# A graph layer in one kernel: the second norm's turned rows are stored and read again by the node features

## The chip, the cores and the metric

The kernel runs on one core of a Trainium2 chip. The metric is device time in microseconds, the median of three runs: 1165.52 us, from 1165.36 to 1166.9. The profile is one further execution, of 1165.6 us, and its span from the first to the last instruction is 1163.6 us.

## The reference, cut to what matters

N = 1250 nodes with 1024 values each. The rows are normalised (xn), and xn goes into two branches: a graph branch, which multiplies it by W, and a mixer, whose first step normalises it a second time before a gain and a shift.

```python
xn = _layernorm(x, axis=-1)
# graph branch
h = xn @ W
al = h @ a_l; ar = h @ a_r
e = exp(-leaky_relu(al[src] + ar[dst], negative_slope=0.1))
h_prime = segment_sum(e[:, None] * h[dst], src) / (segment_sum(e, src)[:, None] + 1e-5)
gnn = elu(h_prime)
# mixer branch
x2 = layer_norm(xn) * ln1_g + ln1_b      # the second norm
q, k, v = x2 @ wq + bq, x2 @ wk + bk, x2 @ wv + bv
# 16 heads: cos and sin of (q @ proj) and (k @ proj), linear attention, @ wo + bo
# then norm, two matrices with relu, the sum of the branches, and a ternary gated layer
```

The mean of xn is nearly zero, and its second norm differs from it by one factor for each row: z = xn * rstd2, where rstd2 = (var2 + eps) ** -0.5.

## The kernel before, in words

All products are made of three matmuls: each operand is split into a high part (a copy in the type that TensorE reads fast, fp32r) and a low part (what the copy lost), and high*low, low*high and high*high are summed. ScalarE (ACT) makes the high parts, VectorE (DVE) or GpSimd (POOL) the low ones. The order of each engine's work is written out by hand, semaphores tie the engines together, and a stage ends with a barrier. The 1250 rows are 10 tiles (NT) of 125 rows (T); K8 = 8 blocks of 128 columns. The stages:

- `count_and_second_norm` (to about 134 us). DVE writes one-hot matrices of the edges and PE multiplies them, window by window (20 windows), into a table of edge counts. ACT copies each window's counts out (`keep_counts`) and SP stores them. Between the windows, by the tables TURNED and LOWS, ACT normalises row tiles twice in one step (`normalise`, with ln_scale and ln_shift), PE turns a pair of tiles (`transposes(u)`, four of eight column blocks for each u), ACT applies gain and shift from PSUM (`affine(u)`: four ACTIVATEs of 250 columns and a high copy of 1000), and DVE makes the low part (`keep_lo(u)`, L535). A DVE instruction that waits holds up the one-hots behind it.
- `linear_attention_and_node_features` (134 to 710 us). A loop over 7 pairs of heads, and then the last pair, mixed with the graph branch's first product. For each node tile i: SP loads x, ACT normalises it once (`normalise(i)`, L1397), PE turns it in eight transposes (`transposes(i)`, L1867), ACT and DVE make high and low of the turned tile (`keep_xt_hi`, L1415; `keep_xt_lo`, L1629), PE multiplies by W (`first_products` and `products`, L1873, 48 matmuls a tile), ACT keeps the high part of h (`keep_h_hi`, L1420), and DVE the low part and two dot products (`keep_h`, L1635 and L1640), after which the PSUM banks are free. Next to this the feed-forward's weights pass through in 12 pieces of 512 KB, twice: first ACT sums their magnitudes (L1403), then, once PE has added up the sums, DVE makes ternary weights of them (`ternary_piece`, three instructions), PE turns these (`turn(n)`, L1922, three in each of the products 6 to 9), ACT keeps the turned piece (`keep_turned`, L1409) and SP stores it (`store_piece`, L1228). There are two slots for pieces in and two for turned pieces out: the piece after next is loaded when a piece is done, and `keep_turned(n)` waits until piece n-2 has been stored. PE makes `turn(n)` only when piece n-1 is kept. SP works through one list of loads and stores in order.
- `attend_over_edges` (from 710 us), `project_attention` and the rest. They read h and the turned ternary weights.

Around the change, the x tiles come through two slots: tile i+2 is loaded when tile i has been transposed.

## Time and profile before

| | us |
|---|---|
| median of three runs | 1165.52 |
| the profiled execution | 1165.6 |
| its span | 1163.6 |
| PE busy in the span | 1123.3 |
| DVE, ACT, POOL busy | 741.8, 693.1, 341.4 |

The profile's page gives for each engine the time in which it executed. PE is TensorE's matmuls and PEld its weight loads, which overlap them. In a timeline a row is a start, a duration, the engine, the line, the output and its inputs, with the idle time before it and what ended that in brackets. Durations of PE overlap: two matmuls that start 0.23 us apart show 0.39 us each, so the pace of PE is read from starts.

### The profile page before, as it was taken

To read this page: it belongs to the slowest core of one execution; us is meant where nothing else is said; L and a number is where in the kernel's file an instruction comes from. 1 tells how busy PE (TensorE), PEld (TensorE's weight loads), DVE (VectorE), ACT (ScalarE), POOL (GpSimd) and SP (SyncE) were. 2 spreads that over 40 slices of the span, in tenths; PEclk is the share of its full clock that TensorE was granted. 3 is DMA by queue.
4 is the path that set the end of the run, shared out by engine and by line. 5 is a ranking of instruction groups with operands and counts; after the bars stand their busy time and mean duration, and the time that the engine had idled before them with its cause. 6 is when DMAs were issued, how large, how long until landed. Compare 5 with 4: busy or idle time off the path is not lost. (4 is left out here: it accounts for less than half of the span.)

```text
span 1163.6 us, 19136 instructions
## 1 busy us (share of the span) xinstructions
PE 1123.3 (97%) x6636; PEld 998.3 (86%) x6636; DVE 741.8 (64%) x1294; ACT 693.1 (60%) x1031; POOL 341.4 (29%) x321
## 2 busy tenths in 40 slices
PE   6899999999999999999899999999999999999997
PEld 3568899999999999999778778999987887887784
DVE  7998656665656565656774777877758323555646
ACT  7765487777777777777875344333345433564554
POOL 4400142424141414141122110577707340211100
PEclk9999999999999999999999999999999999999999
DMA  9001400202020202020537467444365314412103
GB/s 237 25 23 38 118 1 1 76 3 73 8 68 14 62 16 60 20 56 23 179 126 238 137 211 194 88 93 92 93 220 144 89 53 154 134 36 71 37 1 106
DMA packets 73892, 99.46 MB, mean 85 GB/s; under 512 B 27560, under 2 KB 54984, under 8 KB 73325
## 3 DMA queue, kind: packets, MB, share of 16 engines
q1 hardware_dynamic: 70378, 86.11, 26.5%
q0 software_dynamic: 3456, 12.58, 3.5%
q8 instruction: 35, 0.57, 0.2%
q14 instruction: 23, 0.19, 0.1%
HBM read 77.04 MB, written 21.63 MB: 85 GB/s over the span
## 5 line engine op out<-in xcount | busy, mean ns | idle before, releaser
L1276 POOL TENSOR_TENSOR cos_sin_lo<-cos_sin,cos_sin_hi 125x1024 fp32r<-125x1024 f32 (+1 forms) x40 | 95.7, 2392 | 221.8 <-ACT cos_sin_hi L1378 221.8
L1769 PE MATMUL rows_in_psum<-x,mix_hi_q 128*128 128x416 f32 (+1 forms) x384 | 104.0, 352 | 0.0
L1873 PE MATMUL rows_in_psum<-x,xt_hi 128*125 128x512 f32 x320 | 100.4, 395 | 0.0
L984 PE MATMUL rows_in_psum<-h_hi,a_lo 125*125 125x342 f32 x300 | 96.0, 320 | 1.9 <-PEq L1037 1.0
L984 PE MATMUL rows_in_psum<-h_hi,a_hi 125*125 125x342 f32 x300 | 95.7, 319 | 0.0
L984 PE MATMUL rows_in_psum<-h_lo,a_hi 125*125 125x342 f32 x300 | 95.7, 319 | 0.0
L1769 PE MATMUL rows_in_psum<-x,mix_hi_k 128*128 128x416 f32 (+1 forms) x340 | 92.0, 352 | 0.0
L1769 PE MATMUL rows_in_psum<-x,mix_hi_v 128*128 128x416 f32 (+1 forms) x336 | 91.3, 353 | 0.0
L675 PE MATMUL rows_in_psum<-hot_s,hot_k 125*125 125x314 bf16 x396 | 80.5, 325 | 8.7 <-DVE hot_k L568 7.5
L1378 ACT ACTIVATE cos_sin_hi<-cos_sin 125x1024 fp32r<-125x1024 f32 (+1 forms) x80 | 83.6, 1045 | 7.3 <-PE rows_in_psum L1851 5.5
L675 PEld LDWEIGHTS rows_in_psum<-hot_s,hot_k 125*125 125x125 bf16 x396 | 46.2, 142 | 40.7 <-DVE hot_k L568 39.3
L566 DVE TENSOR_SCALAR hot_s<-iota_s,ends 125x628 bf16<-125x628 f16 x198 | 75.7, 382 | 7.3 <-PE rows_in_psum L675 3.4
L1601 DVE TENSOR_SCALAR whole_turns<-rows_in_psum 125x512 f32<-125x512 f32 (+1 forms) x80 | 54.5, 682 | 39.1 <-PE rows_in_psum L1821 36.9
L2267 PE MATMUL rows_in_psum<-wo_rest,at_hi 128*125 128x512 f32 x280 | 76.7, 394 | 0.9 <-DVE wo_rest L127 0.9
L1363 ACT ACTIVATE cos_sin<-part_turn 125x512 f32<-125x512 f32 (+1 forms) x80 | 49.9, 624 | 44.4 <-DVE part_turn L1603 43.5
L1769 PEld LDWEIGHTS rows_in_psum<-x,mix_hi_q 128*128 128x128 f32 x384 | 72.1, 188 | 0.7
L1873 PEld LDWEIGHTS rows_in_psum<-x,xt_hi 128*125 128x125 f32 x320 | 59.4, 186 | 13.8
L1873 PE MATMUL rows_in_psum<-x,xt_lo 128*125 128x512 f32 x160 | 65.5, 410 | 5.6 <-DVE x L1611 5.5
L1769 PE MATMUL rows_in_psum<-x,mix_lo_q 128*128 128x416 f32 (+1 forms) x192 | 67.7, 353 | 0.3 <-DVE xt_lo L1629 0.3
L1607 DVE TENSOR_TENSOR cos_sin_lo<-cos_sin,cos_sin_hi 128x1000 fp32r<-128x1000 f32 (+1 forms) x40 | 63.2, 1579 | 7.6 <-ACT cos_sin_hi L1378 7.1
L1769 PEld LDWEIGHTS rows_in_psum<-x,mix_hi_k 128*128 128x128 f32 x340 | 63.9, 188 | 0.6
L2267 PEld LDWEIGHTS rows_in_psum<-wo_rest,at_hi 128*125 128x125 f32 x280 | 51.7, 185 | 14.5 <-DVE wo_rest L127 1.8
(344 smaller groups left out, 3106.1 us busy)
## 6 DMA issues: line engine op xcount, KB each, us to landing
x_in<-in_x_dram SPq DMA_DIRECT2D x31, 448.0 KB
attn_dram<-attn_t SPq DMA_DIRECT2D x8, 625.0 KB, 4.1
at_in<-attn_dram SPq DMA_DIRECT2D x10, 500.0 KB, 4.6
x_in<-gnn_dram SPq DMA_DIRECT2D x10, 448.0 KB
mix_in_v<-in_L_mix_wv_dram SPq DMA_DIRECT2D x8, 512.0 KB, 6.2
mix_in_k<-in_L_mix_wk_dram SPq DMA_DIRECT2D x8, 512.0 KB, 4.8
mix_in_q<-in_L_mix_wq_dram SPq DMA_DIRECT2D x8, 512.0 KB, 7.0
f_in<-in_L_ffn_w_gate_dram POOLq DMA_DIRECT2D x8, 512.0 KB, 4.4
```

The source lines that it names most:

```text
L566: dve.tensor_scalar(hot_s[:, slot, :], iota_s[:], ends[:, at, 0:1].rearrange("p a b -> p (a b)"), None, ALU.is_equal)
L675: last = pe.matmul(p_cnt[0:T, t % TURNS, n, 0:w], hot_k[:, slot, 0:T], hot_s[:, slot, a:a + w], start=start, stop=False)
L984: last = pe.matmul(p_o[0:T, i % 2, n, 0:H_COLS], stationary(left, i, d), right[:, d, cols], start=(d == 0 and m == 0), stop=(d == NT - 1 a ...
L1276: pool.tensor_tensor(full(cs_lo, k), full(cs, k), f32(full(cs_hi, k)), ALU.subtract).then_inc(s_cslo[0], 1)
L1363: act.activation(step_view(cs, k, 1), rows(part, k), ACT.Sin, scale=TWO_PI)
L1378: act.activation(full(cs_hi, k), full(cs, k), ACT.Copy).then_inc(s_cshi, 1)
L1601: dve.tensor_scalar(flat(whole, k), flat(p_p, k), MAGIC, -MAGIC, ALU.add, ALU.add).then_inc(s_whole, 1)
L1607: dve.tensor_tensor(full(cs_lo, k), full(cs, k), f32(full(cs_hi, k)), ALU.subtract).then_inc(s_cslo[1], 1)
L1769: last = pe.matmul(p_w[:, n, 0:w], left[which][:, k, :], right[:, k, a:a + w], start=(k == 0 and m == 0), stop=(k == K8 - 1 and m == 2))
L1873: last = pe.matmul(p_h(i)[:, n, :], left[i % 2][:, k, :], right[:, k, n * 512:(n + 1) * 512], start=(k == 0 and m == 0), stop=(k == K8 - 1 ...
L2267: last = pe.matmul(p_o[i % 2][0:T, n, :], left[i % 2][:, k, :], right[:, n * 512:(n + 1) * 512], start=(k == 0 and m == 0), stop=(k == K8 ...
```

## The change

In the counting stage, ACT copies the turned tiles 2 to 9 (z, before gain and shift) from PSUM to SBUF, one copy of 128 x 1000 for each u from 2 to 9, ahead of the affine steps, and SP stores each copy to a new DRAM tensor. In node features the tiles 2 to 9 are loaded from there, already turned: their normalise on ACT and their transposes on PE are gone, `keep_xt_hi` and `keep_xt_lo` read SBUF. Tiles 0 and 1 stay as they were. As z carries the factor rstd2, h is multiplied by h_scale = (var2 + eps) * rstd2 when its parts are kept. A tile's slot is now free when its low part has been made, so SP's loads wait for `keep_xt_lo` where they waited for the transposes.

```diff
@@ -94,6 +96,14 @@
 
     def load_x(self, sp, i, slot):
         self.move(sp, self.x_in[:, slot, :], self.x_tiles[bass.ds(i, 1)].rearrange("a p n -> p (a n)"), self.x_loaded[slot])
+
+    def load_z(self, sp, i, slot):
+        for ks in (slice(0, K8 // 2), slice(K8 // 2, K8)):
+            sp.dma_start(self.z_of(slot)[:, ks, :], self.z_dram.rearrange("(k p) t -> p k t", p=128)[:, ks, i * T:(i + 1) * T]
+                         ).then_inc(self.x_loaded[slot], 16)
+
+    def z_of(self, slot):
+        return self.z_in[:, slot, 0:K8 * T].rearrange("p (k t) -> p k t", k=K8)
 
     def wait_x(self, engine, i, slot):
 
@@ -167,6 +177,8 @@
 
 
         xr = [over_hi.put(f"x_rows{i}", [T, D], F32)[:] for i in range(NT - 2)] + [core.attn_t[0:T, 0:D], core.x_in[:, 1, :]]
+        over_first_rows = core.late_hi()
+        z_out = [over_first_rows.put(f"z_out{n}", [128, K8 // 2, 2 * T], F32) for n in range(2)]
         k_hi, k_lo = core.k_hi, core.k_lo
         over_x2 = core.x2_first()
         over_values_t = core.early_lo()
@@ -277,6 +290,8 @@
                 11: ((V1, 0, 4),), 12: ((V1, 4, 8),), 13: ((V2, 0, 3),), 14: ((V2, 3, 6),), 15: ((V2, 6, 8),), 16: ((K1, 0, 3),),
                 17: ((K1, 3, 6),), 18: ((K1, 6, 8),), 19: ((K2, 0, K2_PART),)}
         ENDED = {15: V2}
+        FIRST_STORED = 2
+        STORES = {2: 2, 3: 3, 4: 4, 6: 5, 7: 6, 9: 7, 10: 8, 11: 9}
         DONE_AT = {V0: 1, K0: 2, V1: 3, V2: 4, K1: 5}
         KEYS_KEPT = 12
         VALUES_LOW, KEYS_LOW = 3, 7
@@ -300,6 +315,14 @@
             for t in range(WINDOWS):
                 sp.wait_ge(s_kept, t + 1)
                 core.move(sp, core.counts_of_keys[t * T:(t + 1) * T, :], kept(t), s_cst[t % 2])
+                if t in STORES:
+                    u = STORES[t]
+                    ks, cols = part_of_x2(u)
+                    sp.wait_ge(s_zout, u - FIRST_STORED + 1)
+                    sp.dma_start(core.z_dram.rearrange("(k p) t -> p k t", p=128)[:, ks.start:ks.stop, cols], z_out[u % 2][:]
+                                 ).then_inc(core.z_stored[u % 2], 16)
+            for n in range(2):
+                sp.wait_ge(core.z_stored[n], 16 * (NT - FIRST_STORED) // 2)
 
         @block.gpsimd
         def _(pool):
@@ -359,14 +382,18 @@
                 inverse_root(at + 15, cols, var2, core.rstd2)
                 pool.tensor_tensor(core.ln_scale[:, cols], rstd, rstd2, ALU.mult).then_inc(s_rstd, 1)
                 pool.tensor_tensor(core.ln_shift[:, cols], core.xn_shift[:, cols], rstd2, ALU.mult).then_inc(s_rstd, 1)
+                pool.tensor_tensor(core.h_scale[:, cols], var2[:, cols], rstd2, ALU.mult).then_inc(s_rstd, 1)
 
             factors(0, 0, FIRST_TILES)
             factors(RSTD_STEPS, FIRST_TILES, NT)
+            pool.wait_ge(s_rstd, 2 * RSTD_STEPS)
...
@@ -398,8 +425,13 @@
                 if u >= 2:
                     act.wait_ge(s_lo, u - 1)
                 ks, cols = part_of_x2(u)
+                if u >= FIRST_STORED:
+                    act.wait_ge(s_t, 2 * u + 2)
+                    if u >= FIRST_STORED + 2:
+                        act.wait_ge(core.z_stored[u % 2], 16 * ((u - FIRST_STORED) // 2))
+                    act.activation(z_out[u % 2][:].rearrange("p (a k) t -> p a (k t)", a=2), p_x2(u)[:, :, 0:4 * T], ACT.Copy).then_inc(s_zout, 1)
                 for n, k in enumerate(ks):
-                    if n % 2 == 0:
+                    if u < FIRST_STORED and n % 2 == 0:
                         act.wait_ge(s_t, 2 * u + n // 2 + 1)
                     g = core.cols[:, COLUMN_AT["L0_mix_ln1_g"].start + k:COLUMN_AT["L0_mix_ln1_g"].start + k + 1]
                     b = core.cols[:, COLUMN_AT["L0_mix_ln1_b"].start + k:COLUMN_AT["L0_mix_ln1_b"].start + k + 1]
...
@@ -838,7 +870,7 @@
 
         @block.scalar
         def _(act):
-            act.activation(h_hi[:, NT - 1:NT, 0:D], last_h, ACT.Copy).then_inc(s_hhi9, 1)
+            act.activation(h_hi[:, NT - 1:NT, 0:D], last_h, ACT.Identity, scale=core.h_scale[:, NT - 1:NT]).then_inc(s_hhi9, 1)
...
@@ -1245,13 +1278,16 @@
                 load_w(k)
             lows_done(sp, 4)
             core.move(sp, a_lr, inp["L0_gnn_a"].to_broadcast([T, 2 * D]), s_a)
-            sp.wait_ge(s_xt, 3)
-            core.load_x(sp, 4, 0)
+            sp.wait_ge(s_tlo, 3)
+            core.load_z(sp, 4, 0)
             store(LAST_PAIR)
             for i in range(4, NT + 3):
                 if 4 < i < NT + 2:
-                    sp.wait_ge(s_xt, i - 1)
-                    core.load_x(sp, i % NT, i % 2)
+                    sp.wait_ge(s_tlo, i - 1)
+                    if i < NT:
+                        core.load_z(sp, i, i % 2)
+                    else:
+                        core.load_x(sp, i % NT, i % 2)
                 if i == NT + 2:
 
                     sp.wait_ge(s_tern, 2 * PIECES)
@@ -1409,15 +1445,18 @@
                 act.activation(turned[:, n % 2, :].rearrange("p (b t) -> p b t", b=8), p_wt[:], ACT.Copy).then_inc(s_wk, 1)
 
             def keep_xt_hi(i):
-                act.wait_ge(s_xt, i + 1)
-                if i >= 2:
+                if i < 2:
+                    act.wait_ge(s_xt, i + 1)
+                    act.activation(xt_hi[i][:].rearrange("p (a k) t -> p a (k t)", a=2), p_xt(i)[:, :, 0:4 * T],
+                                   ACT.Copy).then_inc(s_thi, 1)
+                else:
+                    core.wait_x(act, i, i % 2)
                     act.wait_ge(s_h, i - 1)
-                act.activation(xt_hi[i % 2][:].rearrange("p (a k) t -> p a (k t)", a=2), p_xt(i)[:, :, 0:4 * T],
-                               ACT.Copy).then_inc(s_thi, 1)
+                    act.activation(xt_hi[i % 2][:], core.z_of(i % 2), ACT.Copy).then_inc(s_thi, 1)
 
             def keep_h_hi(i):
                 act.wait_ge(s_h, i + 1)
-                act.activation(h_hi[:, i:i + 1, 0:D], p_h(i), ACT.Copy).then_inc(s_hhi, 1)
+                act.activation(h_hi[:, i:i + 1, 0:D], p_h(i), ACT.Identity, scale=core.h_scale[:, i:i + 1]).then_inc(s_hhi, 1)
 
             keep_v(0, 0)
             keep_run(KEY, 0, 1)
@@ -1521,23 +1559,18 @@
             magnitudes(0, 1)
             keep_attention(j, 3)
             keep_h_hi(1)
-            normalise(3)
             magnitudes(2, 3)
             keep_attention(j, 4)
             keep_xt_hi(3)
             magnitudes(4, 5)
-            normalise(4)
             keep_h_hi(2)
             magnitudes(6, 7)
             keep_xt_hi(4)
-            normalise(5)
             magnitudes(8, 9)
             keep_h_hi(3)
             magnitudes(10, 11)
             for i in range(5, NT):
                 keep_xt_hi(i)
-                if i + 1 < NT:
-                    normalise(i + 1)
                 for n in TERNARY_AT.get(i - 2, ()):
                     keep_turned(n)
                 keep_h_hi(i - 1)
@@ -1626,19 +1659,23 @@
 
             def keep_xt_lo(i):
                 dve.wait_ge(s_thi, i + 1)
-                dve.tensor_tensor(xt_lo[i % 2][:].rearrange("p (a k) t -> p a (k t)", a=2), p_xt(i)[:, :, 0:4 * T],
-                                  f32(xt_hi[i % 2][:]).rearrange("p (a k) t -> p a (k t)", a=2),
-                                  ALU.subtract).then_inc(s_tlo, 1)
+                if i < 2:
+                    dve.tensor_tensor(xt_lo[i][:].rearrange("p (a k) t -> p a (k t)", a=2), p_xt(i)[:, :, 0:4 * T],
+                                      f32(xt_hi[i][:]).rearrange("p (a k) t -> p a (k t)", a=2),
+                                      ALU.subtract).then_inc(s_tlo, 1)
+                else:
+                    dve.tensor_tensor(xt_lo[i % 2][:], core.z_of(i % 2), f32(xt_hi[i % 2][:]), ALU.subtract).then_inc(s_tlo, 1)
 
             def keep_h(i):
                 dve.wait_ge(s_hhi, i + 1)
-                dve.tensor_tensor(h_lo[:, i:i + 1, 0:D].rearrange("p a (b n) -> p (a b) n", b=2), p_h(i),
-                                  f32(h_hi[:, i:i + 1, 0:D]).rearrange("p a (b n) -> p (a b) n", b=2), ALU.subtract)
+                scale = core.h_scale[:, i:i + 1]
+                dve.scalar_tensor_tensor(h_lo[:, i:i + 1, 0:D].rearrange("p a (b n) -> p (a b) n", b=2), p_h(i), scale,
+                                         f32(h_hi[:, i:i + 1, 0:D]).rearrange("p a (b n) -> p (a b) n", b=2), ALU.mult, ALU.subtract)
                 for n, dot in enumerate((core.al, core.ar)):
 
                     dve.wait_ge(s_dot, 2 * i + n)
                     last = dve.scalar_tensor_tensor(
-                        junk[:], p_h(i), 1.0, a_lr[:, n * D:(n + 1) * D].rearrange("p (b n) -> p b n", b=2),
+                        junk[:], p_h(i), scale, a_lr[:, n * D:(n + 1) * D].rearrange("p (b n) -> p b n", b=2),
                         ALU.mult, ALU.mult, accum_out=dot[:, i:i + 1])
                     last.then_inc(s_dot, 1)
                 dve.wait_ge(s_dot, 2 * i + 2)
@@ -1996,17 +2031,13 @@
             query_phases(j, 9)
             first_products(1, range(0, half))
             attend(j, 7)
-            transposes(2)
             first_products(1, range(half, K8))
             attend(j, 8)
             first_products(2, range(0, half))
             attend(j, 9)
-            transposes(3)
             first_products(2, range(half, K8))
             for i in range(3, NT):
-                if i + 1 < NT:
-                    transposes(i + 1)
-                else:
+                if i + 1 == NT:
                     pe.wait_ge(s_sc, 1)
                     pe.matmul(p_al0, core.al[:, 0:1].to_broadcast([T, T]), core.ident[0:T, 0:T], start=True, stop=True).then_inc(s_al0, 1)
                 products(i)
```

How it stands on the engines. The first place is ACT in the counting stage, at window 9 (keep_counts, then affine(7)), before:

```order
L389 ACTIVATE x_in<-rows_in_psum 125x314 [waits counts_stored1,window_counted]
L389 ACTIVATE x_in<-rows_in_psum 125x311
L406 ACTIVATE x_rows<-rows_in_psum,columns 128x250 [waits z4_transposed,x2_lo_ready]
L406 ACTIVATE x_rows<-rows_in_psum,columns 128x250
L406 ACTIVATE x_rows<-rows_in_psum,columns 128x250 [waits z4_transposed]
L406 ACTIVATE x_rows<-rows_in_psum,columns 128x250
L411 ACTIVATE x<-x_rows 128x4x250 [waits x2_ready]
```

and in the changed kernel, where z_out is the copy that is stored:

```order
L416 ACTIVATE x_in<-rows_in_psum 125x314 [waits counts_stored1,window_counted]
L416 ACTIVATE x_in<-rows_in_psum 125x311
L432 ACTIVATE z_out_76<-rows_in_psum 128x1000 [waits z_stored1,z4_transposed,x2_lo_ready]
L438 ACTIVATE x_rows<-rows_in_psum,columns 128x250 x4
L443 ACTIVATE x<-x_rows 128x4x250 [waits x2_ready]
L416 ACTIVATE x_in<-rows_in_psum 125x314 [waits counts_stored0,window_counted]
L416 ACTIVATE x_in<-rows_in_psum 125x311
```

One instruction is added ahead of the four affine ones, and it waits for both banks of the transposes and for the store that used the slot before.

The second place is PE at the start of product 6, after the last matmuls of product 5, before (ident,x_in are the transposes of tile 7, ident_b,ternary_out is a turn):

```order
L1873 MATMUL rows_in_psum<-x,xt_hi_4607 125x512 x2
L1867 MATMUL rows_in_psum<-ident,x_in 128x125 [waits xt_lo_ready,xn_ready]
L1867 MATMUL rows_in_psum<-ident,x_in 128x125 x7
L1873 MATMUL rows_in_psum<-x,xt_lo_4606 125x512 [waits h_psum_free,xt_lo_ready]
L1873 MATMUL rows_in_psum<-x,xt_hi_4605 125x512 x2
L1922 MATMUL rows_in_psum<-ident_b,ternary_out 128x128 [waits ternary_transposed_kept,ternary_step,ident_b_ready]
```

and in the changed kernel:

```order
L1908 MATMUL rows_in_psum<-x,xt_hi_4639 125x512 x2
L1908 MATMUL rows_in_psum<-x,xt_lo_4638 125x512 [waits h_psum_free,xt_lo_ready]
L1908 MATMUL rows_in_psum<-x,xt_hi_4637 125x512 x2
L1957 MATMUL rows_in_psum<-ident_b,ternary_out 128x128 [waits ternary_transposed_kept,ternary_step,ident_b_ready]
L1957 MATMUL rows_in_psum<-ident_b,ternary_out 128x128 x7
```

The eight transposes are gone, and nothing else has moved.

The third place is SP in node features, the end of the x loads among the stores of turned pieces, before:

```order
L92 DMA x_in<-in_x_dram 112x1024 [waits xn_transposed]
L93 DMA x_in<-in_x_dram 13x1024
L1228 DMA ternary_dram<-ternary_turned 128x1024 [waits ternary_transposed_kept] x3
L92 DMA x_in<-in_x_dram 112x1024 [waits xn_transposed]
L93 DMA x_in<-in_x_dram 13x1024
L1228 DMA ternary_dram<-ternary_turned 128x1024 [waits ternary_transposed_kept] x3
L92 DMA x_in<-in_x_dram 112x1024 [waits xn_transposed]
L93 DMA x_in<-in_x_dram 13x1024
L1228 DMA ternary_dram<-ternary_turned 128x1024 [waits ternary_transposed_kept] x3
```

and in the changed kernel:

```order
L102 DMA z_in<-z_dram 128x4x125 [waits xt_lo_ready]
L102 DMA z_in<-z_dram 128x4x125
L1261 DMA ternary_dram<-ternary_turned 128x1024 [waits ternary_transposed_kept] x3
L94 DMA x_in<-in_x_dram 112x1024 [waits xt_lo_ready]
L95 DMA x_in<-in_x_dram 13x1024
L1261 DMA ternary_dram<-ternary_turned 128x1024 [waits ternary_transposed_kept] x3
L94 DMA x_in<-in_x_dram 112x1024 [waits xt_lo_ready]
L95 DMA x_in<-in_x_dram 13x1024
L1261 DMA ternary_dram<-ternary_turned 128x1024 [waits ternary_transposed_kept] x3
```

The stores stand behind the same loads as before, but those loads now wait for the low part on DVE (xt_lo_ready).

## Rows read from the trace of the kernel before

**Rows 1.** The page, busy time of each engine (share of the span), instructions.
```profile
PE 1123.3 (97%) x6636; PEld 998.3 (86%) x6636; DVE 741.8 (64%) x1294; ACT 693.1 (60%) x1031; POOL 341.4 (29%) x321
```

**Rows 2.** Stretches: span, busy of PE, PEld, DVE, ACT, POOL; clock, DMA share, GB/s.
```profile
24.00:134.00 110.00, 104.16 (x609) 76.57 (x607) 96.60 (x362) 68.39 (x121) 14.55 (x40) 0.98 0.15 42
590.00:709.90 119.90, 119.73 (x638) 95.95 (x636) 78.93 (x112) 62.32 (x81) 16.66 (x28) 1.00 0.55 170
```

**Rows 3.** Timeline, PE, node features: start, duration, line, output<-inputs, count.
```profile
643.20 0.63 PE L1873 MATMUL rows_in_psum<-x,xt_hi 128*125 128x512 f32 x2
643.67 1.02 PE L1867 MATMUL rows_in_psum<-ident,x_in 125*128 125x125 f32 x8
644.44 0.47 PE L1873 MATMUL rows_in_psum<-x,xt_lo 128*125 128x512 f32 x1
644.75 0.62 PE L1873 MATMUL rows_in_psum<-x,xt_hi 128*125 128x512 f32 x2
...
709.11 0.63 PE L1873 MATMUL rows_in_psum<-x,xt_hi 128*125 128x512 f32 x2
710.74 0.40 PE L984 MATMUL rows_in_psum<-h_hi,a_lo 125*125 125x342 f32 x1 [1.00 <-PEq L1037]
```

**Rows 4.** Timeline, DVE, node features (in brackets: idle before it, releaser).
```profile
644.92 1.23 DVE L1635 TENSOR_TENSOR h_lo<-rows_in_psum,h_hi 125x1024 fp32r<-125x1024 f32 x1 [2.55 <-ACT h_hi L1420]
...
685.53 0.75 DVE L1654 TENSOR_SCALAR below<-f_in,w_scale 128x1024 bf16<-128x1024 f32 x1 [3.50 <-DMA f_in<-in_L_ffn_w_down_dram]
...
691.37 1.20 DVE L1629 TENSOR_TENSOR xt_lo<-rows_in_psum,xt_hi 128x1000 fp32r<-128x1000 f32 x1 [0.15 <-DVE dot_junk L1640]
...
709.02 0.81 DVE L1758 TENSOR_TENSOR a_lo<-z,a_hi 125x625 fp32r<-125x625 f32 x1 [0.80 <-ACT a_hi L1552]
```

**Rows 5.** Tile f_in: who waited for it (us, times), and its landing.
```profile
  DVE below L1654: 10.2, 4
...
DMA to landing us min/median/max: 3.7/4.6/7.0
```

**Rows 6.** Groups by form, ACT: count, busy us and mean ns, idle before.
```profile
L1415 ACT ACTIVATE xt_hi<-rows_in_psum 128x1000 fp32r<-128x1000 f32 x10 | 10.0, 998 | 0.1
L1340 ACT ACTIVATE k_hi<-rows_in_psum,columns 128x416 fp32r<-128x416 f32 x16 | 9.7, 609 | 8.2 <-PE rows_in_psum L1769 8.0
L1420 ACT ACTIVATE h_hi<-rows_in_psum 125x1024 fp32r<-125x1024 f32 x9 | 9.2, 1024 | 18.6 <-PE rows_in_psum L1873 18.6
```

**Rows 7.** Timeline, SP's queue, node features, window 684 to 687.
```profile
684.54 0.40 SPq L93 DMA_DIRECT2D x_in<-in_x_dram  x1
686.38 0.34 SPq L1228 DMA_DIRECT2D ternary_dram<-ternary_turned  x1
```

**Rows 8.** DMA issues, window 590 to 720: count, size, us to landing.
```profile
ternary_dram<-ternary_turned SPq DMA_DIRECT2D x12, 256.0 KB, 3.8
```

**Rows 9.** Timeline, PE, first turn within the last product.
```profile
697.60 0.62 PE L1922 MATMUL rows_in_psum<-ident_b,ternary_out 128*128 128x128 bf16 x8
```

**Rows 10.** Timeline, ACT, counting stage.
```profile
79.32 0.76 ACT L389 ACTIVATE x_in<-rows_in_psum 125x314 uint16<-125x314 f32 x2 [2.29 <-PE rows_in_psum L692]
...
99.89 1.04 ACT L411 ACTIVATE x<-x_rows 128x1000 fp32r<-128x1000 f32 x1
```

**Rows 11.** Timeline, DVE, counting stage.
```profile
95.54 1.20 DVE L535 TENSOR_TENSOR x<-x_rows,x 128x1000 fp32r<-128x1000 f32 x1 [1.33 <-ACT x L411]
...
105.17 1.20 DVE L535 TENSOR_TENSOR x<-x_rows,x 128x1000 fp32r<-128x1000 f32 x1 [0.27 <-ACT x L411]
...
108.50 0.26 DVE L568 TENSOR_SCALAR hot_k<-iota_k,ends 125x125 bf16<-125x125 f16 x1
```

**Rows 12.** Timeline, PE, counting stage, window 13.
```profile
108.56 1.78 PE L675 MATMUL rows_in_psum<-hot_s,hot_k 125*125 125x314 bf16 x12
```

**Rows 13.** DMA queue, 898.5 to 905.4, one at_in tile alone: packets, MB, share.
```profile
q1 hardware_dynamic: 1040, 0.51, 28.3%
```

**Rows 14.** DMA queue, 905.4 to 911.4, one x tile alone.
```profile
q1 hardware_dynamic: 154, 0.51, 26.3%
```

32 lines of the change are left out of this document (19 added, 13 removed).

## The prediction

> **What bounds the kernel now.** First the page's busy line: PE works 1123.3 of 1163.6 us [rows 1], so whatever leaves PE should shorten the kernel unless another engine ends a stage with it. Second the stretches where the change acts [rows 2]. In the counting stage (24 to 134 us) PE is busy 104.16 of 110.0 us and DVE 96.60: there PE waits for one-hots now and then. In node features (590 to 709.9) PE is busy 119.73 of 119.9 us, which looks like the best place to take PE work away. Third, the end of that stage. PE's last product starts at 709.11 and ends near 709.58 (two matmuls at a pace of 0.23 us) [rows 3]. DVE's last instruction starts at 709.02 and takes 0.81: it ends at 709.83 [rows 4]. The next stage starts at 710.74, after a barrier [rows 3]. PE and DVE therefore end within 0.3 us of each other, and only what both give up is gained. DVE's chain is filled with waits of its own: four waits for the piece tile f_in, 10.2 us in all [rows 5].
>
> The profiled execution took 1165.6 us around its span of 1163.6; the median shown is 1165.52. I work against 1165.6 and take 0.1 off at the end.
>
> **What goes on PE.** A group of eight transposes stands 0.77 us ahead of what follows it (643.67 to 644.44), and the high matmuls behind it come 0.31 later where the usual pace is 0.23, so 0.85 us a group [rows 3]. Eight groups are 6.8 us. That is the upper bound of the gain. The eight normalise steps of ACT hide already: ACT works 62 of 120 us there [rows 2] and waits 18.6 us for the h products [rows 6].
>
> **What DVE lets through.** DVE's chain begins after `keep_h_hi(4)`: at 644.92 it had waited 2.55 us for it [rows 4], and that copy waits for the end of product 4 on PE. Ahead of this stand four removed groups (tiles 2 to 5; the group at 643.67 is tile 6's), so DVE's chain starts 4 x 0.85 = 3.4 us earlier. From there on it need not wait for PE: each product is one `keep_h`, one `keep_xt_lo` and three ternary pieces with one wait for a landing. The longest of these waits, 3.50 us, ends at 685.53 [rows 4]. None of the four is for PE, so DVE does not follow PE further. The four waits depend on when a slot of f_in was given back, on DVE itself, and move with it. `keep_h_hi` gets a scale: an ACTIVATE with a column operand over 416 elements takes 609 ns [rows 6], against about 406 at the 0.98 ns an element of the plain copies (998 ns for 1000, 1024 for 1024) [rows 6], so 0.2 us more. DVE's end moves by 3.4 - 0.2 = 3.2 us. `keep_xt_hi` and `keep_xt_lo` read SBUF where they read PSUM; bound: 0.05 us either way on each, which I count as nothing.
>
> **What SP lets through.** The order shows that SP's stores 0, 3 and 6 of turned pieces stand behind loads which used to wait for transposes on PE and now wait for the low part on DVE. Take store 6. It is behind the load of x tile 1, issued at 684.54, and went out at 686.38 [rows 7]. Now that load waits for `keep_xt_lo(9)`, which ended at 691.37 + 1.20 = 692.57 [rows 4], and 3.2 us earlier in the changed kernel: 689.4. The load's issue takes SP some 0.8 us, the store lands 3.8 us later [rows 8], at 694.0. `keep_turned(8)` waits for this and takes 1.0 us, and `turn(9)` waits for `keep_turned(8)`: it starts at about 695.2. It started at 697.60 [rows 9]; by PE's own work alone it would start 6.8 us earlier, at 690.8. The same thing at `turn(3)` and `turn(6)` costs about 1.6 and 1.0 us by the same arithmetic. PE thus runs into these waits up to what DVE allows. From `turn(9)` to PE's end there were 709.58 - 697.60 = 11.98 us, so PE ends near 707.2, 2.4 us earlier than before, and DVE near 706.6. I take 2.5 for the stage (bounds 2.2, if the stores land late, and 6.8).
>
> **What the counting stage pays.** The eight z copies on ACT are 128 x 1000 from PSUM, the shape of L1415: 998 ns each [rows 6], 8 us of ACT. Where ACT waits for PE's window (2.29 us before 79.32 [rows 10]) the copy fills idle time, and so I cost those up to u=6 at nothing. From u=7 on DVE waits for ACT: it waited 1.33 us for u=7's high copy ahead of 95.54 and 0.27 ahead of 105.17 for u=9's [rows 11]. Every us added to ACT there is added to DVE's wait. u=7 costs DVE 0.95 (the copy less what ACT waited anyway), and PE's windows, which need the one-hots behind it, the same. The high copy of u=8 (99.89 [rows 10]) and that of u=9 both get a copy ahead, so u=9 comes 2.1 late, 1.15 more than u=7's delay. DVE's one-hots are close ahead of PE: one ends at 108.76 [rows 11], when PE has just begun window 13's twelve matmuls at 108.56 [rows 12], and I estimate the cover at 0.45 us (somewhat more than one pair). PE starts the heads 0.95 + 1.15 - 0.45 = 1.65 us later. The heads run at a full PE, so this persists. Bounds: 0 if DVE's later work catches up, since PE idles 110.0 - 104.2 = 5.8 us in that stretch [rows 2]; 3 if both waits, 0.95 and 2.1, add up in full. I take 1.65, by the rows of the two waits.
>
> **What costs nothing.** SP's stores of z (DMA share 0.15 in that stretch [rows 2]); POOL's extra small steps (POOL works 14.55 of 110 us [rows 2]); `keep_counts` a us later, as its two slots cover it; the scaled dot products, which already had a multiplication by 1.0; the load of z, needed a whole product after its issue, against 3.7 to 7.0 us of landing [rows 5]. If that cover were gone, PE would wait at the start of each product by what the landing exceeds it.
>
> **Sum.** -2.5 + 1.65 = -0.85: 1165.6 - 0.85 - 0.1 = 1164.65, so 1164.7. Its own range is 1163.3 (stage at -3.2, counting at 1.0) to 1166.4 (stage at -2.2, counting at 3).
>
> **A rule against the change.** A z tile is read in runs of 500 bytes. The trace has one load in the same form: at_in alone in its stretch moves 0.51 MB in 1040 packets and takes 28.3% of 16 engines for 6.9 us, 1.95 us [rows 13]; an x tile alone, with 154 packets, 26.3% of 6.0 us, 1.58 us [rows 14]. The small packets cost 0.37 us a tile. The Trainium skill, "DMA: Bandwidth & Descriptors", section Specifications, gives 512 bytes as the least transfer that reaches line rate. By that rule the load would slow what shares the queues with it; by the rows it is a fifth dearer, which the forecast takes as nothing. It has a result of its own, rival C.
>
> **The rivals.**
> A. PE alone decides: DVE's waits shrink when PE runs ahead and the pieces come in time. For it: the four waits, 10.2 us, are more than the 3.6 us that DVE lacks, and the DMA share is only 0.55 [rows 2, 5]. Against: the pieces are asked for by DVE, not by PE, and the turns stand behind SP's list. Time: -6.8 + 1.65 = -5.15, 1160.4.
> B. The copies in the counting stage hide wholly, by the 5.8 us of PE idle [rows 2]. Against: DVE's waits at u=7 and u=9 [rows 11]. Time: -2.5, 1163.0.
> C. Slower: the z loads delay the pieces f_in, in the three waits ahead of `keep_xt_lo(9)` and the one behind it, by d each. PE's end goes with 3d (through store 6), DVE's with 4d. The sum is the larger of -0.85 + 3d and -1.55 + 4d: slower than before from d = 0.28 us, and by over 0.2% from d = 0.97. For it: the landings already spread from 4.6 (median) to 7.0 us [rows 5], and the z tile takes 0.37 us more [rows 13, 14]. Against: 0.37 is the whole of it if nothing queues, and each z load replaces an x load of equal size. At d = 1.0: +2.45, 1168.0.
> That the change doesn't do what it says is excluded by the order: the eight groups are gone.
>
> **Chances.** Forecast 0.50, A 0.20, B 0.14, C 0.16. A difference of 0.2%, 2.3 us, is about what can be told from none. Faster by more: all of A, half of B (it lies just at the limit), 0.04 of the forecast's edge: 0.31. Slower by more: 0.09 of C and 0.01 of the forecast. The rest, 0.59, is the same. The range holds A's time and most of C's: 1160.4 to 1167.7.
>
> **What would show it.** In node features: PE's transposes x16 instead of x80; DVE's last instruction about 3.2 us earlier after the stage's start; PE waiting for ACT at `turn(3)`, `turn(6)`, `turn(9)`; SP's store 6 issued just behind `keep_xt_lo(9)`; the four f_in waits still near 10 us together (A: clearly less; C: over 11, with landings above 4.6). In the counting stage: DVE's wait ahead of L535 grown by about 1 us at u=7 and 2 us at u=9, and the heads starting 1.65 us later (B: not at all). The forecast is wrong if the stage shortens by over 4 us, if the copies take well over 1 us, or if PE's waits in the counting stage grow at other windows than 12 to 14.

## The result and the profile after

Twenty runs of each kernel give 1168.32 us (1166.66 to 1170.56) against 1165.89 (1164.75 to 1167.32): a ratio of 1.0019, with a 95% interval from 1.0013 to 1.0025. The forecast was 1164.7 with a range up to 1167.7, so the median lies above the range. The change made the kernel some 2.3 us slower, and the forecast had the sign wrong.

The page and the stretches of the kernel after, in the form of [rows 1, 2]:

```profile
PE 1120.6 (96%) x6572; PEld 994.2 (85%) x6572; DVE 743.3 (64%) x1294; ACT 692.1 (59%) x1031; POOL 342.0 (29%) x324
```

```profile
24.00:134.00 110.00, 103.70 (x596) 75.13 (x596) 96.67 (x361) 74.39 (x128) 14.95 (x42) 0.97 0.26 79
590.00:710.00 120.00, 114.57 (x574) 90.68 (x573) 81.33 (x112) 54.16 (x76) 17.43 (x30) 0.99 0.56 172
```

PE lost 64 matmuls and 2.7 us of busy time; in node features it now stands idle for 5.4 of 120 us where it was full. ACT has 6 us more in the counting stage. The timeline of the kernel after shows where each part of the delay arises (start, duration, engine, line, output<-inputs; in brackets the idle time before and what ended it):

```profile
97.00 1.20 DVE L567 TENSOR_TENSOR x<-x_rows,x 128x1000 fp32r<-128x1000 f32 x1 [2.22 <-ACT x L443]
107.83 1.21 DVE L567 TENSOR_TENSOR x<-x_rows,x 128x1000 fp32r<-128x1000 f32 x1 [1.47 <-ACT x L443]
136.96 0.56 PE L1832 MATMUL rows_in_psum<-ident,v_t 128*125 128x128 f32 x3 [0.45 <-PEq L174]
643.18 1.28 DVE L1672 SCALAR_TENSOR_TENSOR h_lo<-rows_in_psum,h_scale,h_hi 125x1024 fp32r<-125x1024 f32 x1 [2.15 <-ACT h_hi L1459]
...
668.67 0.61 PE L1957 MATMUL rows_in_psum<-ident_b,ternary_out 128*128 128x128 bf16 x8 [1.87 <-ACT ternary_turned L1445]
670.91 0.75 DVE L1691 TENSOR_SCALAR below<-f_in,w_scale 128x1024 bf16<-128x1024 f32 x1 [4.08 <-DMA f_in<-in_L_ffn_w_up_dram]
684.00 0.61 PE L1957 MATMUL rows_in_psum<-ident_b,ternary_out 128*128 128x128 bf16 x8 [2.52 <-ACT ternary_turned L1445]
699.27 0.61 PE L1957 MATMUL rows_in_psum<-ident_b,ternary_out 128*128 128x128 bf16 x8 [0.65 <-ACT ternary_turned L1445]
710.48 0.81 DVE L1795 TENSOR_TENSOR a_lo<-z,a_hi 125x625 fp32r<-125x625 f32 x1 [0.80 <-ACT a_hi L1585]
712.19 0.40 PE L1017 MATMUL rows_in_psum<-h_hi,a_lo 125*125 125x342 f32 x1 [0.78 <-PEq L1070]
```

Now the lateness of the kernel after at the same instructions. The heads start at 136.96; the same row of before is the first one here:

```profile
134.20 0.56 PE L1795 MATMUL rows_in_psum<-ident,v_t 128*125 128x128 f32 x3 [0.45 <-PEq L164]
570.21 0.47 PE L1873 MATMUL rows_in_psum<-x,xt_lo 128*125 128x512 f32 x1 [1.56 <-DVE x L1611]
729.71 0.32 PE L984 MATMUL rows_in_psum<-h_lo,a_hi 125*125 125x342 f32 x1
855.09 0.31 PE L984 MATMUL rows_in_psum<-h_hi,a_hi 125*125 125x342 f32 x1
```

and of the kernel after:

```profile
571.98 0.47 PE L1908 MATMUL rows_in_psum<-x,xt_lo 128*125 128x512 f32 x1 [1.55 <-DVE x L1644]
731.34 0.32 PE L1017 MATMUL rows_in_psum<-h_lo,a_hi 125*125 125x342 f32 x1
857.45 0.31 PE L1017 MATMUL rows_in_psum<-h_hi,a_hi 125*125 125x342 f32 x1
```

DVE's third low part of the counting stage stands ahead of most of the copies' cost. Before and after:

```profile
62.25 1.20 DVE L535 TENSOR_TENSOR x<-x_rows,x 128x1000 fp32r<-128x1000 f32 x1
62.82 1.20 DVE L567 TENSOR_TENSOR x<-x_rows,x 128x1000 fp32r<-128x1000 f32 x1
```

So +0.57 at that low part, +2.76 at the heads' start, +1.77 at the first product, +1.45 at the edge stage (712.19 against 710.74 [rows 3]), +1.63 after its first steps and +2.36 at its last matmul. The counting stage costs 2.8 (2.2 of it from the third low part on), the heads give back 1.0, node features give back only 0.3, and the edge stage, which the change does not touch, adds 0.9.

Two of these numbers hold something that is not the change's. In some executions stretches of some 4 us run at a lower granted clock, behind waits of PE that all kernels have alike. The first place is at 56 to 64 us, the second behind a wait of 1.86 us near 586 us. In the form of [rows 2], the first place before and after, and the second before and in before_split (run 14), which up to there is the kernel before:

```profile
56.00:64.00 8.00, 5.35 (x34) 3.21 (x32) 7.12 (x24) 6.52 (x12) 0.00 (x0) 1.00 0.07 21
56.00:64.00 8.00, 5.68 (x30) 3.67 (x29) 6.72 (x22) 6.72 (x11) 0.00 (x0) 0.79 0.25 85
586.20:590.20 4.00, 3.60 (x22) 2.87 (x21) 2.91 (x3) 3.72 (x6) 1.36 (x2) 1.00 0.27 60
586.20:590.20 4.00, 3.82 (x13) 3.21 (x14) 2.33 (x6) 3.19 (x6) 1.01 (x2) 0.57 0.17 41
```

The first place costs 0.57 us at the third low part (62.82 against 62.25) and is the rest of the heads' late start. The second costs 0.9 us of the node features: DVE's first row with the output ternary_out comes 78.4 to 78.5 us behind the first product in the kernels with z loads that have it, and 77.5 in those that have not (after, after_again, four_tiles, both_free). It has to be borne in mind for every stage below. With neither this one nor a later one the changed kernel takes 138.99 us from the first product to the edge stage (after_again), with a later one 140.21 (after), with both 141.18 to 141.27 (z_tiles, packed, copy_last); the old node features take 140.28 to 140.53 with neither (before, copies_only, alloc_only).

### The profile page after: what moved, and what is told of

The parts are those of the page before. It is cut to its first block and busy times, and to the rows that moved or that the text cites. A ratio compares the mean times of both kernels' runs of the same rounds, so it can differ in the third digit from the quotient of the medians.

```text
span 1166.1 us, 19016 instructions
## 1 busy us (share of the span) xinstructions
PE 1120.6 (96%) x6572; PEld 994.2 (85%) x6572; DVE 743.3 (64%) x1294; ACT 692.1 (59%) x1031; POOL 342.0 (29%) x324
```

## The experiments

Sixteen runs in four groups, each timed in five rounds beside the kernel before on the same chip; the ratios are to it, with their 95% intervals. "Stage" is the time from the first product's row to the first row of the edge stage: 140.53 before, 140.21 after.

**1. The changed kernel again** (after_again). 

> The changed kernel once more, to be compared with the others of this group. By the trace the heads start 2.76 us later, 1.0 us of it comes back within the heads, node features give back 0.3 us, and the edge stage (710 to 864 us) adds 1.0 us by a matmul pace of 160.7 instead of 159.7 ns. Theory 1: the pace of the edge stage is one execution's chance; then its profile shows another pace, and the time lies 1.4 to 2.4 us above before. Theory 2: it belongs to the changed kernel; then the pace is again 0.6% slower and the time is 2.2 to 2.7 us above before.

Measured: 1168.41, ratio 1.0022 (1.0013 to 1.0031). The edge stage's 800 matmuls took 126.13 us again (126.11 in the first trace, 125.38 before), the stage 138.99, the f_in waits 11.3. The slower edge stage belongs to the kernel.

**2. The copies alone** (copies_only): in the kernel before, with the tensor h_scale and POOL's steps for it, which nothing here uses,

```diff
+                    act.activation(z_out[u % 2][:]..., p_x2(u)[:, :, 0:4 * T], ACT.Copy).then_inc(s_zout, 1)
...
+                    sp.dma_start(core.z_dram..., z_out[u % 2][:]).then_inc(core.z_stored[u % 2], 16)
```

> The kernel before with only the z copies and their stores in the counting stage (nothing reads them). Theory 1, the counting stage pays on ACT: heads start 2.7 us later than before, 1.0 of it is covered by waits that the kernel before had early in the heads, and the time is +1.8 us. Rival: the counting stage costs only what I had forecast, 1.65 us, and the rest of its delay comes from the second kernel's other edits; time +0.6 to +1.0 after the cover in the heads. If the edge stage's slower pace comes with the copies, +2.8.

Measured: 1168.08, ratio 1.0021 (1.0012 to 1.0030): as slow as the whole change. Its heads start at 137.24, and DVE's two waits in the counting stage read as in the kernel after:

```profile
97.28 1.20 DVE L567 TENSOR_TENSOR x<-x_rows,x 128x1000 fp32r<-128x1000 f32 x1 [2.22 <-ACT x L443]
108.11 1.20 DVE L567 TENSOR_TENSOR x<-x_rows,x 128x1000 fp32r<-128x1000 f32 x1 [1.48 <-ACT x L443]
```

The stage takes 140.43, as before, and the edge stage's 800 matmuls take 126.10. So this half of the change costs as much as the whole, and the other half, in node features, gave nothing. About 0.7 of the 2.5 us is not the copies' but that of the new tensor h_scale, which this kernel allocates too (runs 5 and 6).

**3. The stores ahead of the loads** (stores_first): in SP's list of the changed kernel

```diff
-                if 4 < i < NT + 2:
-                    sp.wait_ge(s_tlo, i - 1)
...
                 for n in TERNARY_AT.get(i - 4, ()):
                     store_piece(n)
+                if 4 < i < NT + 2:
+                    sp.wait_ge(s_tlo, i - 1)
...
```

> The changed kernel with each x or z load in SP's list moved behind the three stores of its product. Theory 1 (the stores stand behind loads that wait for the low part on DVE): PE's waits at turns 3, 6 and 9 (1.87, 2.52, 0.65 us) and ACT's at keep_turned 2, 5, 8 (7.9, 8.4, 6.9 us) mostly go; the end of the stage is then DVE's, and as DVE's chain was late by its f_in waits, the stage gains 1 to 2 us against the changed kernel. Theory 2 (DVE's chain alone sets the end, the stores only fill PE's slack): within 0.5 us of the changed kernel, although PE's waits go.

Measured: 1167.62, 1.0017 (1.0008 to 1.0026), 0.8 below the changed kernel beside it (the intervals overlap). The trace is clearer than the time: the stage is 138.26 (with the low-clock stretch near 586 us, which after_again has not), PE's waits for ACT at the turns are gone, DVE's f_in waits are 9.7. Part of the gain is lost again: PE now stood idle for 4.20 us before the edge stage, as it had ended some 3.5 us ahead of DVE, and the granted clock from 709 to 714 us was 0.66.

**4. Longer runs in DRAM** (z_tiles): `self.z_dram[i, :, ks, :]`, a tile's half in runs of 2000 bytes. 

> The changed kernel with z in DRAM tile by tile, so that a load reads runs of 2000 bytes instead of 500 (the stores still write runs of 500 bytes, as two transfers each). Rival C (the small packets of the z loads delay the pieces f_in): DVE's four f_in waits, 12.5 us, fall back towards 10.2, and the time falls by 1 to 2.3 us. Theory 1 (the loads collide in time, whatever their packets): DVE's waits stay over 11.5 us and the time moves by less than 0.7 us.

Measured: 1168.05, 1.0020 (1.0011 to 1.0029), f_in waits 11.5 against 11.3 in the changed kernel beside it. Rival C of the prediction, which came nearest in time with 1168.0, falls as far as it rests on the small packets: four times longer runs in the loads change neither the waits nor the time (the stores keep their runs of 500 bytes). The small price of short packets in [rows 13, 14], 0.37 us a tile, was the better guide. The rule of 512 bytes (the Trainium skill, "DMA: Bandwidth & Descriptors", section Specifications) may hold for the rate of such a transfer, but it decides nothing here.

**5. One unused tensor** (alloc_only): the kernel before with

```diff
+        core.h_scale = core.keep("h_scale", [T, NT], F32)
```

> The kernel before with one line more: a tensor of 125 x 10 numbers (as h_scale) is allocated and never used, so that what is allocated behind it stands 64 bytes further on in SBUF. All five traces of kernels with the z copies show the edge stage's matmuls 0.6% slower than before (800 matmuls in 126.1 us instead of 125.4) although nothing in that stage is changed. Theory 1 (the place of the tensors sets the pace): this kernel shows 126.1 too, and is 0.7 to 0.9 us slower than before. Rival (the pace goes with what comes ahead of the stage): 125.4, and a time like before.

Measured: 1166.32, 1.0006 (0.9997 to 1.0015). The first and the last of the 800 matmuls:

```profile
729.26 0.32 PE L984 MATMUL rows_in_psum<-h_lo,a_hi 125*125 125x342 f32 x1
855.37 0.31 PE L984 MATMUL rows_in_psum<-h_hi,a_hi 125*125 125x342 f32 x1
```

126.11 us in place of 125.38, from nothing but the place of the tensors behind: the 40 bytes a partition of this one move them by 64. The time agrees (+0.6) but does not tell by itself.

**6. The same bytes, no shift** (packed):

```diff
-        core.h_scale = core.keep("h_scale", [T, NT], F32)
+        three = core.keep("ln_shift_xn_shift_h_scale", [T, 32], F32)
+        core.ln_shift, core.xn_shift, core.h_scale = (three[:, n * NT:(n + 1) * NT] for n in range(3))
```

> The changed kernel with h_scale put into the unused bytes behind ln_shift and xn_shift (one tensor of 128 bytes a partition for the three), so that everything behind stands where it stood in the kernel before. Theory 1: the edge stage is back at 125.4 us for 800 matmuls and the time falls by 0.7 to 0.9 us against the changed kernel, to 1.5 to 1.9 above before. Rival: no change, 2.5 above before.

Measured: 1167.27, 1.0011 (1.0002 to 1.0019), and 125.36 us for the 800 matmuls:

```profile
733.09 0.32 PE L1017 MATMUL rows_in_psum<-h_lo,a_hi 125*125 125x342 f32 x1
858.45 0.31 PE L1017 MATMUL rows_in_psum<-h_hi,a_hi 125*125 125x342 f32 x1
```

In all eighteen traces the pace followed this switch: 125.35 to 125.39 where h_scale is packed or absent, 126.08 to 126.13 where it is a tensor of its own.

**7. The copy behind the high copy** (copy_last): the z copy of u after its affine steps and x2_hi, with PE waiting for it. 

> The changed kernel with ACT's z copy behind the affine steps and the high copy of its tile half instead of ahead of them; PE waits for the copy before it uses these banks again. Theory 1 (the copies cost because DVE waits for the high copies behind them, at u = 4, 7 and 9): only the copies of earlier tiles delay a high copy, DVE's waits ahead of L535's like fall by about 1 us each at u = 7 and 9, and the heads start 1.0 to 2.0 us earlier than in the changed kernel; time 0.6 to 1.6 us lower. Rival (ACT is full there, so it is the sum of its work that counts, wherever the copy stands): the heads start within 0.4 us of 136.96.

Measured: 1168.71, 1.0034 (1.0021 to 1.0046) from six runs. DVE's wait at u = 7 is 1.32 as before the change, but u = 8 now waits 0.86 and u = 9 0.79. The heads start at 136.23, 0.5 to 0.7 earlier than in the two traces of the changed kernel, which neither theory had. But the third low part stands at 62.34 here and at 62.82 there, and counted from it the heads start 73.89 behind instead of 74.14 (71.95 before the change). Only 0.25 us are gained by moving the copy, which is the rival's side: where the copy stands hardly matters. Why the kernel is not faster by even that stays open.

**8. Half pieces** (half_pieces): the changed kernel with 256 KB instead of 512 KB per piece in the ternary pass. Half the weights are stale there. 

> The changed kernel with only half of each f_in piece loaded in the ternary pass (256 KB; the other half of a slot keeps what the piece before left there). Theory 1 (DVE's chain, with its waits for f_in, sets the end of node features once PE has lost the transposes): the four waits nearly go, 12.5 us to under 2, DVE follows PE, and the stage ends 3 to 5 us earlier than in the changed kernel. Rival (SP's order alone holds the stage): the f_in waits go, PE still waits for ACT at turns 3, 6 and 9, and the stage gains less than 1.5 us.

Measured: 1163.89, 0.9987 (0.9978 to 0.9996), stage 137.59. I had expected the waits to vanish; they fell to 6.5, and PE still waited 3.5 us in all at three turns. Both bounds are there.

**9. Both freed** (both_free): half pieces and stores first. 

> The changed kernel with half-size f_in pieces in the ternary pass and also the stores ahead of the loads in SP's list. The half pieces alone took the stage from 139.0 to 141.2 us (four traces, first product to edge stage) to 137.6, the stores alone to 138.3. Theory 1 (two bounds one behind the other, DVE's f_in waits and SP's order): together 134.5 to 136.5, PE's waits at the turns under 0.5 us in all, time 1.0 to 2.5 us below that of the half pieces alone. Rival (one of them is enough): within 0.7 us of the half pieces alone.

Measured: 1163.13, 0.9982 (0.9973 to 0.9991), stage 135.12, no wait of PE at a turn. The stage lost 2.5 us more by its trace, 0.9 of which is the low-clock stretch near 586 us, which half_pieces has and both_free has not; in the time it is 0.6 by ratio, with intervals that overlap. So two bounds one behind the other, by the trace, where PE's waits at the turns are gone as well; the times do not show it. Half the weights are stale here as well.

**10. The kernel before with the new wait** (before_low), here and in front of the load of tile 4:

```diff
                     sp.wait_ge(s_xt, i - 1)
+                    sp.wait_ge(s_tlo, i - 1)
                     core.load_x(sp, i % NT, i % 2)
```

> The kernel before in which SP's loads of the x tiles 4 to 9, 0 and 1 wait for the low part on DVE as well as for the transposes, as the changed kernel has it. Nothing else changes. Theory 1 (this wait costs by itself: it puts the stores of pieces 0, 3, 6 behind DVE, and x loads beside the f_in pieces): PE waits at turns 6 and 9, the f_in waits rise from 10.2 to over 11 us, time +0.5 to +2. Rival (it matters only where PE runs ahead): within 0.4 us of before.

Measured: 1169.52, 1.0037 (1.0023 to 1.0051), from five runs; stage 143.29 instead of 140.53, f_in waits 12.5 instead of 10.2. Its chain, from DVE's low part by SP and ACT to PE:

```profile
687.93 0.75 DVE L1656 TENSOR_SCALAR below<-f_in,w_scale 128x1024 bf16<-128x1024 f32 x1 [4.63 <-DMA f_in<-in_L_ffn_w_down_dram]
693.77 1.20 DVE L1631 TENSOR_TENSOR xt_lo<-rows_in_psum,xt_hi 128x1000 fp32r<-128x1000 f32 x1 [0.15 <-DVE dot_junk L1642]
695.04 0.33 SPq L92 DMA_DIRECT2D x_in<-in_x_dram  x1
695.86 5.53 SPq L1228 DMA_DIRECT2D ternary_dram<-ternary_turned  x3
700.02 1.02 ACT L1411 ACTIVATE ternary_turned<-rows_in_psum 128x1024 bf16<-128x1024 bf16 x1 [8.13 <-DMA ternary_dram<-ternary_turned]
701.19 0.61 PE L1924 MATMUL rows_in_psum<-ident_b,ternary_out 128*128 128x128 bf16 x8 [1.91 <-ACT ternary_turned L1411]
```

Against [rows 7] the store leaves at 695.86 instead of 686.38, because the load ahead of it in SP's list waits until 694.97, the end of the low part. No transposes are removed and no z is loaded here: this one wait costs 4.3 us by the ratio (2.7 to 5.9) and 2.8 in the trace's stage. The changed kernel has the same wait, so this is what its removed transposes have to pay for.

**11. Stores first, packed** (stores_packed). 

> The changed kernel with the stores ahead of the loads and h_scale in unused bytes. If the two effects add: 0.8 and 0.7 to 1.1 us below the changed kernel each, so 1.5 to 1.9 below it, 0.6 to 1.0 above before. If the gain of the stores was chance: as the packed one alone, 1.5 above before.

Measured: 1166.70, 1.0008 (0.9999 to 1.0017), which is 0.9 above before: the time expected if the two add. The intervals of the two alone (1.0017 and 1.0011) overlap with it, so the sum is in keeping with the times, not shown by them.

**12. Four tiles** (four_tiles, and again as four_again): z only for tiles 2 to 5, the rest as before, h_scale packed as in run 6.

```diff
+        STORES = {t: u for t, u in {...}.items() if u < PAST_STORED}      # PAST_STORED = PAST_Z = 6
...
+                    if i < PAST_Z + 2:
+                        sp.wait_ge(s_tlo, i - 1)
+                    else:
+                        sp.wait_ge(s_xt, turn_count(i - 2) + 1)
...
+                if PAST_Z <= i + 1 < NT:
+                    transposes(i + 1)
```

> Only tiles 2 to 5 take the new way (four z copies, u = 2 to 5); tiles 6 to 9 are loaded, normalised and transposed as before, their x loads wait for the transposes again, and h_scale lies in unused bytes as in the run before. Theory 1 (the copies that cost are those of u = 7 to 9; DVE's chain starts behind product 4, so only the transposes of tiles 2 to 5 move it; the loads of 6 to 9 are what couples SP to DVE): heads within 0.7 us of before, the stage's end about 3 us earlier than before, time 2.0 to 3.5 us below before and 4.5 below the changed kernel. Rival (the gain of node features is lost to f_in waits whichever tiles are stored): time within 1 us of before.

> The kernel with four tiles once more, beside the two that are compared with it. 2.0 to 2.6 us faster than before, as in its first run (ratio 0.9977).

Measured: 1163.44, 0.9977 (0.9967 to 0.9988), and 1162.64, 0.9974 (0.9965 to 0.9983). It is faster than the kernel before and the changed one. DVE's counting waits are those of [rows 11], 1.33 and 0.28, and the heads start 71.95 behind the third low part in four_again, as before the change, although POOL computes h_scale here too: its steps cost nothing. PE's last product ends 135.7 us behind the first one in the first trace, against 139.4 before: 3.6 less, where the four groups of transposes at 0.85 are 3.4. The second trace has the low-clock stretch near 586 us (136.7), and its stage takes 137.19. In the first trace one f_in wait was 5.30 us, the stage 139.12, and PE, idle for 3.21 before the edge stage, ran it at a granted clock of 0.66 for the first 5 us.

**13. Six tiles** (six_tiles). 

> As the kernel with four tiles, but tiles 2 to 7 take the new way (copies of u = 6 and 7 too). By the rows the copy of u = 7 costs DVE 0.9 us in the counting stage, and the transposes of tiles 6 and 7 stand behind the place from which DVE's chain runs. Theory 1: 0.5 to 2 us slower than four tiles. Rival (each pair of transposes removed pays 1.7 us): 0.8 us faster.

Measured: 1162.73, 0.9976 (0.9967 to 0.9985), against 1162.64 for four tiles beside it: neither theory, the same time. What it costs stands in the trace: DVE waits 2.22 at u = 7 instead of 1.33. What it gives stands there too: PE's last product ends 135.9 us behind the first one instead of 136.7 in four_again, both with the low-clock stretch near 586 us. One pays for the other.

**14. DVE's order** (before_split, four_split): in products 6 to 8

```diff
-                if i + 1 < NT:
+                if i + 1 < NT and i < 6:
                     keep_xt_lo(i + 1)
...
                 for n in TERNARY_AT.get(i, ()):
                     ternary_piece(n)
+                    if n % 3 == 0 and 6 <= i and i + 1 < NT:
+                        keep_xt_lo(i + 1)
```

> The kernel before with one change of DVE's order: in products 6 to 8 the low part of the next tile is made behind the first of the three ternary pieces instead of ahead of it, so that 1.2 us of work lie between the free slot and the piece that waits for it. Theory 1 (PE binds the kernel before, DVE's end is only level with it): the f_in waits fall from 10.2 to about 7, DVE's last instruction comes 2 to 3 us earlier, and the time stays within 0.7 us of before, as PE has no gap to give. Rival (DVE alone holds the end): 2 to 3 us faster.

> The kernel with four tiles and the same change of DVE's order. Theory 1 (there PE has finished and DVE's chain with its f_in waits sets the end): the waits fall by 2.5 to 3.5 us, the stage ends 0.7 to 2.5 us earlier than with four tiles alone, and the time is 0.7 to 2.5 us below its 1163.4. Rival (PE's work or SP sets the end there too): within 0.5 us of 1163.4.

Measured: before_split 1164.89, 0.9996 (0.9987 to 1.0005): the f_in waits fell from 10.2 to 6.2, DVE's end came 2 us earlier than PE's, and the time stayed. In the kernel before PE's work sets the end. four_split 1161.77, 0.9969 (0.9957 to 0.9981), the lowest of all, though not told apart from four tiles (0.9974) by their intervals. The f_in waits fell to 5.6, but the stage, 137.59, is no shorter than the 137.19 of four_again: here PE's work sets the end, the rival's case. DVE is well ahead of PE:

```profile
704.30 0.81 DVE L1819 TENSOR_TENSOR a_lo<-z,a_hi 125x625 fp32r<-125x625 f32 x1 [0.80 <-ACT a_hi L1603]
706.46 0.63 PE L1932 MATMUL rows_in_psum<-x,xt_hi 128*125 128x512 f32 x2
707.41 0.39 PE L1017 MATMUL rows_in_psum<-h_hi,a_lo 125*125 125x342 f32 x1 [0.32 <-PEq L1070]
```

## Why the prediction was wrong, step by step

- **Removed PE work, 6.8 us.** Right, as far as it can be read. From the first product to product 7 PE gained what seven groups make. The first matmul of that product, before and after:

```profile
670.27 0.47 PE L1873 MATMUL rows_in_psum<-x,xt_lo 128*125 128x512 f32 x1
665.94 0.39 PE L1908 MATMUL rows_in_psum<-x,xt_lo 128*125 128x512 f32 x1
```

  With the 1.77 of the stage's later start that is 6.1 us (seven times 0.85 are 6.0).
- **DVE's chain begins 3.4 earlier.** Right: 643.18 is 1.74 ahead of 644.92 [rows 4], and with the 1.77 of the later start that is 3.5.
- **"The four waits ... move with it."** This step failed, and it did most to turn the sign. From `keep_h(4)` to its end DVE took 68.11 us instead of 64.91. The f_in waits grew from 10.2 [rows 5] to 12.5 (11.3 in the second trace), and 15 scaled instructions of 1.28 instead of 1.22 to 1.23 add 0.8; the prediction had put the scaled dot products at nothing. I priced the new wait of SP's loads only for what PE waits for, not for what the transfers meet where they now start: behind `keep_xt_lo` come the load, then at once the stores that stood behind it, and then the piece f_in that DVE waits for. before_low shows the same rise to 12.5 without any z. The last piece of the kernel after (load and stores had left from 692.92 on, shown below) and the same place in stores_first:

```profile
695.24 0.74 POOL L1316 DMA_DIRECT2D f_in<-in_L_ffn_w_down_dram  x1 [6.41 <-DVE ternary_out L1694]
700.40 0.75 DVE L1691 TENSOR_SCALAR below<-f_in,w_scale 128x1024 bf16<-128x1024 f32 x1 [3.17 <-DMA f_in<-in_L_ffn_w_down_dram]
```

```profile
685.50 4.48 SPq L1261 DMA_DIRECT2D ternary_dram<-ternary_turned  x2
691.29 0.33 SPq L94 DMA_DIRECT2D x_in<-in_x_dram  x1
693.61 0.74 POOL L1316 DMA_DIRECT2D f_in<-in_L_ffn_w_down_dram  x1 [6.42 <-DVE ternary_out L1694]
697.93 0.76 DVE L1691 TENSOR_SCALAR below<-f_in,w_scale 128x1024 bf16<-128x1024 f32 x1 [2.34 <-DMA f_in<-in_L_ffn_w_down_dram]
```

  In both the load leaves 2.32 us ahead of the piece; only the stores have left earlier in stores_first, and DVE's wait is 2.34 instead of 3.17 there (and 2.04 instead of 3.21 one product before; 9.7 in all, 10.3 in stores_packed). So the load by itself does not lengthen the piece's landing; the stores that leave between the two do, as far as these two kernels tell. That they do so by sharing the DMA engines is argued from their times, not shown.
- **SP's stores behind the loads.** Right in kind: the load left at 692.92, as `keep_xt_lo(9)` ended at 692.90, the store at 693.75, and ACT had waited 6.86 us for it at 698.10:

```profile
692.92 0.33 SPq L94 DMA_DIRECT2D x_in<-in_x_dram  x1
693.30 0.40 SPq L95 DMA_DIRECT2D x_in<-in_x_dram  x1
693.75 5.72 SPq L1261 DMA_DIRECT2D ternary_dram<-ternary_turned  x3
698.10 1.02 ACT L1445 ACTIVATE ternary_turned<-rows_in_psum 128x1024 bf16<-128x1024 bf16 x1 [6.86 <-DMA ternary_dram<-ternary_turned]
```

  It took 4.35 us instead of 3.8. With `keep_xt_lo(9)` late as well, `turn(9)` started at 699.27, by the stage's own clock 0.1 earlier than in [rows 9] where I had 2.4. The stage gained 0.3, not 2.5 (1.5 in the second trace, and 0.7 lost in z_tiles and packed); the bound of 2.2 that I gave was none.
- **What a wait of PE costs.** Missed. Behind the 2.52 us at `turn(6)` the granted clock was 0.57 for 4 us, which is mostly the lower level of 1.2 GHz, and PE's lead shrank by another 1.6 us there (from 0.68 ahead of the old trace at 684.00 to 0.87 behind at 688.15). In after_again, with waits of 2.04, 1.30 and 2.19 at the three turns, no such stretch follows, and its stage is 1.2 us shorter. The stretch in after:

```profile
684.00:688.00 4.00, 4.00 (x17) 3.20 (x18) 2.29 (x4) 2.71 (x3) 0.00 (x0) 0.57 0.78 245
```

- **The copies on DVE, 0.95 and 1.15.** Right: DVE's rows at u = 7 and 9 grew by 0.89 (2.22 for 1.33) and 1.20 (1.47 for 0.27 [rows 11]), alike in all traces with eight copies ahead of the affine steps.
- **"I estimate the cover at 0.45."** Wrong: PE had no cover. The 2.09 of DVE arrive in full: from the third low part to the heads it is 74.14 us after and 71.95 before, 2.19 more. The other 0.6 to 0.7 of the heads' late start stood in the trace of after at 63 us already (a row at 62.72 before stands at 63.42). That is the low-clock stretch at 56 to 64 us, which before_split, without any copy, has too (clock 0.81 there), and stores_first, with all copies, has not (third low part at 62.28). So it is not the change's: the copies cost 2.2.
- **"The heads run at a full PE, so this persists."** Wrong by 1.0. ACT's first normalise had waited 1.53 us for x tile 0, and PE a little later 1.00 for POOL; with the later start these are 0.65 and 0.36, which is luck for the changed kernel and was in no term.
- **The edge stage.** Not in the sum: 0.73 us from 64 bytes of SBUF.
- **The sum.** -2.5 + 1.65 was forecast; the traces have -0.3 for the stage, +2.8 - 1.0 for the counting stage and the heads, and +0.9 for the edge stage, together +2.4.

As to the rivals: A (PE alone decides) held only up to product 7. B, the copies hidden wholly, is refuted by copies_only. C gave nearly the time and the sign of the waits (over 11 us), but its cause, the z loads, is refuted: before_low has the longer waits without them, and z_tiles clears the small packets. The longer waits come to 0.6 us for each piece, not 1.0; with that C's own sum gives 1166.4, so its 1168.0 came near by luck.

## What to carry to other kernels

A buffer whose reader moves to another engine moves the load that refills it, and with it everything behind that load in its queue's list: price when each of these transfers now leaves, those behind the load too, and which transfer on the critical path they meet. Cut a change into the part that reaches the end of the stage and the part that does not: four of eight tiles gave a gain of 2.6 us here, and their copies cost nothing that the trace shows. Before trusting a small difference in an untouched stage, put the new buffers where they shift nothing.
